# Layer-0 attention with the softmax division moved to the read-out, and an earlier first read-out in the experts

**Profiler page.** The page is one execution under the profiler, slowest core; times in us unless marked ns, Lnnn a source line. Parts: engine busy times, 40 slices in busy tenths (PEclk is TensorE's granted clock), DMA queues, the critical chain, the costliest instruction groups (busy, mean ns, idle before and its releaser), DMA issues. The chain is left out here.

```text
span 7384.8 us, 151886 instructions
## 1 busy us (share of the span) xinstructions
PE 6849.5 (93%) x47456; PEld 4249.4 (58%) x47456; DVE 5365.9 (73%) x12955; ACT 4035.2 (55%) x9389; POOL 3717.6 (50%) x2394
## 2 busy tenths in 40 slices
PE   8699998989999999999999999999999998439999
PEld 5477775655555555554554554554555545338888
DVE  5599995667767767776776776777777765438888
ACT  2499992215665665665665665665665663024444
POOL 5111102215665665665665665666666665455553
PEclk9799999979999999999999999999999999769999
DMA  8534326851021021011012012012011004512221
GB/s 245 131 73 91 70 65 213 255 163 25 13 59 33 13 54 39 12 46 45 15 42 48 15 37 53 12 37 56 12 31 43 5 5 131 158 44 60 64 59 31
DMA packets 385430, 480.29 MB, mean 65 GB/s; under 512 B 64064, under 2 KB 341810, under 8 KB 380663
## 3 DMA queue, kind: packets, MB, share of 16 engines
q1 hardware_dynamic: 361991, 429.57, 22.6%
q0 software_dynamic: 22640, 40.75, 1.9%
HBM read 301.23 MB, written 188.86 MB: 66 GB/s over the span
## 5 line engine op out<-in xcount | busy, mean ns | idle before, releaser
L1418 DVE TENSOR_REDUCE a_tops<-a_ps 128x1 f32<-128x448 f32 x5600 | 3087.3, 613 | 1160.4 <-PE a_ps L1314 1138.5
L1548 POOL TENSOR_TENSOR a_added<-a_P 128x896 f32<-128x896 f32 x1344 | 2800.2, 2103 | 1776.4 <-ACT a_P L1524 1776.4
L1524 ACT ACTIVATE a_P<-a_ps 128x448 f32<-128x448 f32 (+1 forms) x5600 | 2656.5, 547 | 1806.6 <-PE a_ps L1387 1784.2
L1387 PE MATMUL a_ps<-a_qp,a_kp 98*128 98x448 f32 (+1 forms) x5600 | 2187.4, 396 | 34.0 <-ACT a_P L1524 23.1
L1314 PE MATMUL a_ps<-a_kp,a_qp 96*128 96x448 f32 x4704 | 1744.9, 381 | 0.6
L1387 PEld LDWEIGHTS a_ps<-a_qp,a_kp 98*128 98x128 f32 (+1 forms) x5600 | 1038.9, 187 | 1178.8 <-ACT a_P L1524 579.7
L1340 PE MATMUL a_ps<-a_P,a_vt 128*32 128x448 f32 (+1 forms) x11200 | 1327.6, 546 | 0.0
L1314 PEld LDWEIGHTS a_ps<-a_kp,a_qp 96*128 96x128 f32 x4704 | 879.7, 187 | 234.7 <-DVE a_tops L1418 145.7
L1356 PE MATMUL a_ps<-a_added,a_ones 128*32 128x448 f32 x5376 | 645.2, 552 | 0.0
L1340 PEld LDWEIGHTS a_ps<-a_P,a_vt 128*32 128x32 f32 (+1 forms) x11200 | 289.2, 109 | 510.9 <-issue 379.1
L682 ACT ACTIVATE n_P<-n_sm,n_mx 112x280 f32<-112x280 f32 x896 | 468.1, 522 | 96.9 <-DVE n_mx L629 96.7
(11 more groups left out here) (196 smaller groups left out, 7860.4 us busy)
## 6 DMA issues: line engine op xcount, KB each, us to landing
a_qp<-scratch_q SPq DMA_DIRECT2D x168, 224.0 KB, 3.8
a_hk<-scratch_k SPq DMA_DIRECT2D x84, 392.0 KB, 6.2
a_kp<-scratch_k SPq DMA_DIRECT2D x96, 320.0 KB, 5.0
scratch_t<-o_ts SPq DMA_DIRECT2D x56, 448.0 KB, 5.5
n_vt<-scratch_vw SPq DMA_DIRECT2D x64, 343.0 KB
e_w<-in_w SPq DMA_DIRECT2D x16, 1024.0 KB, 6.8
scratch_vw<-p_vs SPq DMA_DIRECT2D x56, 224.0 KB
scratch_y0T<-n_yT SPq DMA_DIRECT2D x32, 392.0 KB
```

The lines of the kernel that those rows point to most:

```text
L1387: pe.matmul(PS[0:rows_of(t), i_s % 3, 0:GW], kp[0:98, hh, 128 * t:128 * t + rows_of(t)], qp[0:98, hh, GW * j:GW * j + GW], start=True, sto ...
L1418: dve.tensor_reduce(tops[0:rows_of(t), slot, k:k + 1], PS[0:rows_of(t), bank, 0:GW], AX_X, ALU.max).then_inc(topped, 1)
L1524: act.activation(P[0:rows_of(t), (2 * n + pair) % (2 * RING), hh % 2, :], PS[0:rows_of(t), (4 * n + hh) % 3, 0:GW], ACT.Exp).then_inc(expe ...
L1548: pool.tensor_tensor(added2[:, a % 6, :, :], P[:, (2 * n + pair) % (2 * RING), :, :], P[:, (2 * n + 2 + pair) % (2 * RING), :, :], ALU.add ...
```

**Starting point.**

| what | value |
|---|---|
| profiled execution, its own time | 7386.59 us |
| its span | 7384.8 us |
| TensorE busy over the span | 6849.5 us (93%) |
| VectorE busy over the span | 5365.9 us (73%) |
| ScalarE busy over the span | 4035.2 us (55%) |
| 600 to 700 us (layer-0 attention): PE, DVE, ACT busy | 95.09, 94.35, 94.38 us, granted clock 0.98 |
| 800 to 900 us (layer-0 attention): PE, DVE, ACT busy | 94.04, 89.89, 89.18 us, granted clock 0.93 |
| last exponential of the layer-0 attention starts at | 1120.0 us |
| 6900 to 7000 us (experts): PE, DVE, ACT busy | 93.46, 89.51, 43.20 us, granted clock 1.00 |

**Task.**

```python
# layer 0: 8 heads, each query sees a 7x7 window of keys
attn = einsum('bhijc,bhikjlc->bhijkl', q, k_win) + bias
attn = softmax(attn.reshape(B, nh, H, W, K * K), axis=-1)
out  = einsum('bhijkl,bhikjld->bhijd', attn, v_win)
x = x + (out @ Wp + bp)
# layer 1: full attention (not touched), then 8 experts, 1960 slots each
hmid = relu(einsum('ecd,edf->ecf', buf, w1) + b1)
ybuf = einsum('ecf,efd->ecd', hmid, w2) + b2
y = nan_to_num(ybuf[idx, pos] * (prb * kept), nan=0.0, posinf=10000.0, neginf=-10000.0)
```

**Change tried.** In layer 0's attention P is no longer multiplied with the inverted sums. VectorE inverts the four sums of a block in one instruction, spreads them to a tile of 112 x 128, TensorE transposes that tile into the output bank behind the value product, and VectorE copies it to SBUF and multiplies it in at the read-out. TensorE's turning of P now waits for the exponential alone. The copy of the turned chunks of every fourth head goes from ScalarE to VectorE. VectorE's order for a block n is now read-out of n-4, inversion for n-1, maxima of n, copy for n-2; before, it was read-out of n-4, maxima of n, normalisation of n-1.

In the experts the normalisation is cut in two. The first half (statistics, variance plus epsilon) stays where it was; the read-out of the group's first tile now comes next, ahead of the second half (wait for ScalarE's root, reciprocal, normalised tiles).

```diff
@@ -575,9 +578,14 @@
             def turn(it, n):
                 for hh in range(4):
                     m = 4 * n + hh
-                    since(pe, copied, it, U, bank_free_at(m) + 1)
+                    held = it * U + bank_free_at(m)
+                    if held >= 0:
+                        if held % 4 == 3:
+                            pe.wait_ge(last_copied, held // 4 + 1)
+                        else:
+                            pe.wait_ge(copied, 3 * (held // 4) + held % 4 + 1)
                     pe.matmul(PS[0:TT, turn_bank(m), 384:384 + TT], idn[:, :], idn[:, :], start=True, stop=True)
-                    pe.wait_ge(normed, it * U + m + 1)
+                    pe.wait_ge(exped, it * U + m + 1)
                     for c, k0 in enumerate(CHUNK_FROM):
                         last = pe.transpose(PS[0:CHUNK, turn_bank(m), TT * c:TT * c + TT], P[:, m % RP, k0:k0 + CHUNK],
                                             idn[:, :])
@@ -585,7 +593,8 @@
 
             def mix(it, n):
                 rb, tc = divmod(n, COL_BLOCKS)
-                pe.wait_ge(copied, it * U + 4 * n + 4)
+                pe.wait_ge(copied, 3 * (it * NBLK + n + 1))
+                pe.wait_ge(last_copied, it * NBLK + n + 1)
                 if tc == 0:
                     pe.wait_ge(v_loaded[rb % 2], it * (2 * NV) + (rb // 2 + 1) * NV)
                 since(pe, out_read, it, NBLK, n)
@@ -593,7 +602,8 @@
                     for hh in range(4):
                         last = pe.matmul(PS[32 * hh:32 * hh + 32, OUT, 0:TT], vt[:, rb % 2, tc, c, 32 * hh:32 * hh + 32],
                                          PTs[:, (4 * n + hh) % 8, TT * c:TT * c + TT], start=(c == 0), stop=(c == 2))
-                last.then_inc(mixed, 1)
+                pe.wait_ge(widened, it * NBLK + n + 1)
+                pe.transpose(PS[:, OUT, 128:128 + TT], wide[:, n % 4, :], idn[:, :]).then_inc(mixed, 1)
 
             def body(it, first):
                 for n in range(NBLK):
@@ -630,22 +640,32 @@
                                              scale=1.0, scalar=3.0e38, op0=ALU.add, op1=ALU.min,
                                              accum_out=mx[:, m % 8:m % 8 + 1]).then_inc(maxed, 1)
 
-            def normalise(it, n, pair):
-                m = 4 * n + 2 * pair
-                dve.wait_ge(exped, it * U + m + 2)
-                dve.reciprocal(rc[:, m % 8:m % 8 + 2], rs[:, m % 8:m % 8 + 2]).then_inc(inverted, 1)
-                dve.wait_ge(inverted, it * (U // 2) + m // 2 + 1)
-                for k in (m, m + 1):
-                    dve.tensor_scalar(P[:, k % RP, :], P[:, k % RP, :], rc[:, k % 8:k % 8 + 1], None, ALU.mult)\
-                       .then_inc(normed, 1)
+            def invert(it, n):
+
+                dve.wait_ge(exped, it * U + 4 * n + 4)
+                dve.reciprocal(rc[:, n % 2, :], rs[:, 4 * (n % 2):4 * (n % 2) + 4]).then_inc(inverted, 1)
+                dve.wait_ge(inverted, it * NBLK + n + 1)
+                since(dve, mixed, it, NBLK, n - 3)
+                dve.tensor_copy(wide[:, n % 4, :].rearrange("p (h d) -> p h d", h=4),
+                                rc[:, n % 2, :].unsqueeze(2).to_broadcast([TT, 4, 32])).then_inc(widened, 1)
+
+            def copy_last(it, n):
+
+                m = 4 * n + 3
+                dve.wait_ge(turned, it * U + m + 1)
+                since(dve, mixed, it, NBLK, n - 1)
+                dve.tensor_copy(PTs[:, m % 8, :], PS[0:CHUNK, turn_bank(m), 0:3 * TT]).then_inc(last_copied, 1)
 
             def read_out(it, n):
                 rb, tc = divmod(n, COL_BLOCKS)
                 dve.wait_ge(mixed, it * NBLK + n + 1)
+                dve.tensor_copy(scales[:, :], PS[:, OUT, 128:128 + TT]).then_inc(scales_read, 1)
                 if tc == 0:
                     since(dve, stored, it, 4 * 16, 16 * (rb - 3))
-                dve.tensor_copy(yT[:, 14 * W * rb:14 * W * (rb + 1)].rearrange("p (i c) -> p i c", c=W)[:, :, 8 * tc:8 * tc + 8],
-                                PS[:, OUT, 0:TT].rearrange("p (i s) -> p i s", s=SUB)).then_inc(out_read, 1)
+                dve.wait_ge(scales_read, it * NBLK + n + 1)
+                dve.tensor_tensor(yT[:, 14 * W * rb:14 * W * (rb + 1)].rearrange("p (i c) -> p i c", c=W)[:, :, 8 * tc:8 * tc + 8],
+                                  PS[:, OUT, 0:TT].rearrange("p (i s) -> p i s", s=SUB),
+                                  scales[:, :].rearrange("p (i s) -> p i s", s=SUB), ALU.mult).then_inc(out_read, 1)
 
             def body(it, first, fresh):
                 for n in range(NBLK):
@@ -655,24 +675,27 @@
                         read_out(it, n - 4)
                     elif not first:
                         read_out(it - 1, NBLK - 4 + n)
+                    if n >= 1:
+                        invert(it, n - 1)
+                    elif not first:
+                        invert(it - 1, NBLK - 1)
                     maxima(it, n)
-                    if n >= 1:
-                        normalise(it, n - 1, 0)
+                    if n >= 2:
+                        copy_last(it, n - 2)
                     elif not first:
-                        normalise(it - 1, NBLK - 1, 0)
-                    if n >= 1:
-                        normalise(it, n - 1, 1)
-                    elif not first:
-                        normalise(it - 1, NBLK - 1, 1)
+                        copy_last(it - 1, NBLK - 2 + n)
 
             dve.memset(qn[:, :, :], 0.0).then_inc(zeroed, 1)
             dve.memset(vt[0:14, :, :, 2, :], 0.0).then_inc(padded, 1)
             for it in range(ITS):
                 body(it, it == 0, it % B == 0)
-            for pair in range(2):
-                normalise(ITS - 1, NBLK - 1, pair)
-            for n in range(NBLK - 4, NBLK):
-                read_out(ITS - 1, n)
+            invert(ITS - 1, NBLK - 1)
+            read_out(ITS - 1, NBLK - 4)
+            copy_last(ITS - 1, NBLK - 2)
+            read_out(ITS - 1, NBLK - 3)
+            copy_last(ITS - 1, NBLK - 1)
+            read_out(ITS - 1, NBLK - 2)
+            read_out(ITS - 1, NBLK - 1)
 
         @block.scalar
         def _(act):
@@ -692,6 +715,8 @@
                 for n in range(NBLK):
                     for hh in range(4):
                         exponential(it, 4 * n + hh)
+                        if hh == 3:
+                            continue
                         if n >= 2:
                             copy_turned(it, 4 * n - 8 + hh)
                         elif not first:
@@ -700,7 +725,8 @@
             for it in range(ITS):
                 body(it, it == 0)
             for m in range(U - 8, U):
-                copy_turned(ITS - 1, m)
+                if m % 4 < 3:
+                    copy_turned(ITS - 1, m)
 
     nc.clear_and_free_semaphores(sems)
     nc.all_engine_barrier()
@@ -2168,7 +2194,7 @@
                 dve.wait_ge(loaded[p], (i + 1) * 64)
                 dve.tensor_copy(tok[:, p, :], tab[:, p, :, 0]).then_inc(told, 1)
 
-            def normalise(ch, e, p, g):
+            def spread_of(ch, e, p, g):
 
                 tiles = range(4 * g, min(4 * g + 4, ST))
                 for t in tiles:
@@ -2181,8 +2207,15 @@
                 for t in tiles:
                     last = dve.bn_aggr(mv[0:size(t), t, :], stats[0:size(t), t, :])
                 ch.after(last)
-                inverse_root(dve, ch, rstd[:, 4 * g:tiles[-1] + 1], mv[:, 4 * g:tiles[-1] + 1, 1], 1e-5,
-                             spread, rooted, e * SG + g + 1)
+                roots = rstd[:, 4 * g:tiles[-1] + 1]
+                dve.tensor_scalar(roots, mv[:, 4 * g:tiles[-1] + 1, 1], 1e-5, None, ALU.add).then_inc(spread, 1)
+
+            def normalise(ch, e, p, g):
+
+                tiles = range(4 * g, min(4 * g + 4, ST))
+                roots = rstd[:, 4 * g:tiles[-1] + 1]
+                dve.wait_ge(rooted, e * SG + g + 1)
+                ch.after(dve.reciprocal(roots, roots))
                 for t in tiles:
                     s = size(t)
                     if g >= 1 or not isinstance(e, int) or e >= 1:
@@ -2239,17 +2272,21 @@
                         low_of_turned(e, g + 1)
                     elif more:
                         low_of_turned(e + 1, 0)
+                    tiles = range(4 * g, min(4 * g + 4, ST))
+                    if g < SG - 2:
+                        spread_of(ch, e, p, g + 2)
+                    elif more:
+                        spread_of(ch, e + 1, 1 - p, g + 2 - SG)
+                    scale(tiles[0])
                     if g < SG - 2:
                         normalise(ch, e, p, g + 2)
                     elif more:
                         normalise(ch, e + 1, 1 - p, g + 2 - SG)
                     if g == 0 and more:
                         tell(i + p, 1 - p)
-                    tiles = range(4 * g, min(4 * g + 4, ST))
-                    for t in tiles:
+                    for t in tiles[1:]:
                         scale(t)
-                        if t > tiles[0]:
```

(11 more changed lines are left out.)

**After the run.** Run time went up by 1.5%.

The changed kernel takes 7495.73 us (median of 4 runs, 7492.24 to 7498.17) against 7384.23 us. The ratio is 1.0148, with a 95% interval of 1.013 to 1.0165.

A forecast was written before the change was run, and what follows sets the result against it. It took a ring through VectorE's inversion and ScalarE's exponentials to bound the layer-0 attention at about 4.1 us a block. 7384 + 100 (attention) - 19 (experts) = 7465 us, range 7405 to 7525 us.

The forecast's parts named there:

- The forecast's ring of 4.1 us: Layer-0 attention: last exponential of n-1, inversion, spreading copy, first maximum, exponentials of n close a loop of about 4.1 us a block.
- The attention's loss: Layer-0 attention: 224 x 0.4 = 90 us more, and perhaps 10 us where passes meet.
- the subtraction of 3.70 us: Layer-0 attention: a block takes about 4.1 us against 3.70, so 224 x 0.4 = 90 us more.
- the meeting of passes: Layer-0 attention, where passes meet: perhaps 10 us more.
- 620 us over 671 heads: Layer-0 attention before, 500 to 1120 us: 0.925 us a head, 3.70 us a block, pass-end waits and lower clock included.
- two passes over P: Layer-0 attention: work VectorE was said to lose, so that by sums of work a block would shrink.
- By sums of work: Layer-0 attention: ScalarE left with 4 x 0.51 + 3 x 0.35 = 3.1 us a block, so a block would shrink.
- its other way out: Layer-0 attention: ring hides in slack, blocks 3.1 to 3.3 us, gain some 110 us, 7255 us; faster by over 0.2%: 0.10.
- The experts' gain: Experts: about half of TensorE's wait for the first read-out is won, 32 x 0.6 = 19 us.
- only half of TensorE's wait for the first read-out would go: Experts: wait cost 28.8 us in 22 groups, 1.3 us each; second read-out no earlier, so about half is won.
- Both terms: Layer-0 attention's 100 us more and the experts' 19 us less.

**Why the time rose, and where the forecast was right and wrong.**

**The main cause is the place of the inversion in VectorE's order: moving it back gives 110 of the 111.5 us.** In the changed kernel VectorE inverts the sums of block n-1 and spreads them before it takes the maxima of block n. All that waits for the first maximum, ScalarE's exponentials and over them TensorE's turning, then comes later by these two instructions, and the next inversion comes behind it again. A block took 4.07 us in the trace, against 3.42 us before. With the inversion moved behind the maxima and nothing else changed, the kernel took 7385.5 us instead of 7495.7 and the attention 859.8 us instead of 969.2: 0.34 us in each of 224 blocks, 76 us, and 33 us in what lies outside the blocks at full clock. Doubling the spreading copy in front of the maxima cost 100 us, 31 of them by its own time and the rest where GpSimd's casts held it up; doubling it behind the maxima cost 4 us, within the scatter. The other two parts of the change nearly cancel: 31 us more in the attention, and 24 to 33 us less in the experts.

**The forecast's ring of 4.1 us: the size was right, the path nearly.** The forecast ran it through ScalarE: 3.2 us from the first exponential of a block to the end of the fourth, and 0.95 us for reciprocal, spreading copy, maximum and hand-overs. Measured, ScalarE stands idle 0.91 us and the block is 4.07 us. But in the steady blocks the inversion did not wait for the fourth exponential. It started 0.19 us behind the read-out ahead of it, as it does where nothing is waited for, and 0.08 us or more behind the end of the fourth exponential's accumulator read, where a real wait ended in 0.03 us. The path that closed last was transpose of the scales, read-out, inversion, spreading copy, maximum, exponential, copy, turning of the fourth head, value product, transpose: 4.07 us. The forecast had said of TensorE and the rest of VectorE only that they fit into 4.1 us. The ring that it drew comes to about 4.02 us by the trace, so that the two agree so closely is chance; both hold the inversion ahead of the maximum, and so the forecast of what this order costs holds for either. Which ring closes last is read from the timeline; no run opened one and left the other.

**The attention's loss was sized too small, 100 us against 140.1.** The failing step is the subtraction of 3.70 us, the mean of a block before, from 4.1 us. The mean holds passes' ends, hold-ups by GpSimd and stretches at the lower clock; the ring's 4.1 us were of a block at full clock with none of these. The forecast put 10 us in their place, for the meeting of passes. Like against like it is 4.07 - 3.42 = 0.65 us, times 224 = 146 us. What lies outside the full-clock blocks hardly changed, 63 us before and 58 after, and 146 less 5.5 is the 140 us. The meeting of passes did not get dearer: the seven blocks there took 5.11 to 5.14 us before and 4.07 to 5.21 us after. Two small slips of the forecast changed nothing: 620 us over 671 heads are 0.924 us, not 0.925, and VectorE loses one multiplication of each head's P, not two passes over P.

**The work saved did not shorten the block.** By sums of work the forecast had ScalarE at 3.1 us a block, and its other way out was blocks of 3.1 to 3.3 us if no ring held them. With the inversion behind the maxima they took 3.73 us, above the 3.42 of before although ScalarE has a copy less and VectorE no longer passes over P. The reason, read from the timeline, is a ring that was there before the change too. These are rows of the timeline of the kernel with only the experts changed, whose attention is that of before:

```profile
1051.75 0.78 PE L594 MATMUL n_ps<-n_PTs,n_vt 98*32 98x112 f32 x24
...
1052.47 0.40 PE L571 MATMUL n_ps<-n_kp,n_qp 16*112 16x280 f32 x4
...
1053.00 0.45 DVE L629 CUSTOM_DVE_ANT_0 n_sm<-n_ps,n_bias 112x280 f32<-112x280 f32 x1
...
1053.13 0.45 ACT L689 ACTIVATE n_PTs<-n_ps 98x336 f32<-98x336 f32 x1
...
1053.49 0.53 ACT L682 ACTIVATE n_P<-n_sm,n_mx 112x280 f32<-112x280 f32 x1
...
1054.02 0.43 ACT L689 ACTIVATE n_PTs<-n_ps 98x336 f32<-98x336 f32 x1
...
1054.50 0.45 PE L579 MATMUL n_ps<-n_idn 112*112 112x112 f32 x2
...
1055.17 0.58 PE L594 MATMUL n_ps<-n_PTs,n_vt 98*32 98x112 f32 x15
```

Scores to maximum 0.53, to exponential 0.49, to copy 0.53, to the turning of the fourth head 0.48, to the value product 0.67, and from there to the next scores 0.72 us: 3.42 us, the whole block. ScalarE alone was nearly as full: its copy at 1053.13 is followed by the exponential 0.36 us later, where the other three pairs of a block are 0.33 us apart, so without this ring its four exponentials and four copies would have taken 3.39 us. The dropped multiplication of P is in neither, and the moved copy is in ScalarE's order only, so the ring kept the block long. The transpose of the inverted sums is in the ring, with 0.25 us; with inversion and read-out both behind the maxima the block was 3.70 us and TensorE busy for 99 of 100 us.

So what remains of the loss without the inversion ahead of the maxima, 859.8 - 829.1 = 31 us of attention, is two things. Blocks at full clock are 0.31 us longer, 69 us in all, which is put down to the work added to TensorE and to the read-out; what lies outside them is 39 us less, 24 against 63 us. That this sum of hand-overs, and not TensorE's fullness, sets the 3.70 us is read from the timeline and was not isolated by a run. No run had the transpose alone taken out.

**The experts' gain was probably sized too small: 19 us against 24 us with only the experts changed (interval 14 to 30 us, so 19 us is not excluded) and 28 to 33 us in the two profiles.** The failing step is that only half of TensorE's wait for the first read-out would go, because the second read-out comes no earlier. The wait fell from 38.3 us to 8.0 us, far below half. Before, all of it was at the third tile of a group; after, 1.8 us are left there and 6.2 us have moved to the fourth tile, which waits for the second read-out. So with the first read-out early the third tile mostly starts on time, and by its end the second read-out has mostly been made.

Both terms were too small and of opposite sign, so they offset one another in part, which is luck: the sum, 7465 us, came within 31 us of 7495.7. What remains is the attention's 40 us less the 5 to 14 us of the experts.

**What to carry to other kernels.**

Before moving an instruction in an in-order engine, write down the rings: from an instruction of block n through its releasers, over all engines, to the same instruction of block n+1. In these runs the longest ring set the block though ScalarE stood idle for 0.91 us of 4.07 in it. A copy added outside the ring cost nothing that could be measured. The same copy inside it cost 0.14 us a block, the time by which it put off the next instruction (its own duration is 0.23 us), and more where something held it up. Look at rings that nearly tie: the forecast wrote down one, and another was 0.05 us longer. Take all terms of such a comparison from blocks in the same condition, here two neighbouring blocks at full clock, and carry what lies outside (pass ends, low clock) as a term of its own.

**What the runs showed of the hardware that was not expected.**

A short VectorE copy from SBUF to SBUF took up to twelve times its length while GpSimd cast the queries and keys in SBUF. In the changed kernel 27 of the 224 spreading copies took 0.44 us or more, and each of them ran beside such a cast. These are the durations (min/median/max ns), and one of the long ones:

```profile
L649 DVE COPY n_wide<-n_rc x224: 226/227/2766, 289.6 to 1257.3; 112x128 f32<-112x128 f32 x112
```

```profile
399.81 1.61 POOL L549 CAST n_qp<-n_qn 128x784 fp32r<-128x784 f32 x1 [26.92 <-PE n_ps L574]
...
400.06 1.45 DVE L649 COPY n_wide<-n_rc 112x128 f32<-112x128 f32 x1
...
401.36 2.22 POOL L552 CAST n_kp<-n_kn 128x1120 fp32r<-128x1120 f32 x1
401.42 0.44 DVE L639 CUSTOM_DVE_ANT_0 n_sm<-n_ps,n_bias 112x280 f32<-112x280 f32 x1
...
401.90 0.53 ACT L705 ACTIVATE n_P<-n_sm,n_mx 112x280 f32<-112x280 f32 x1 [2.13 <-DVE n_mx L639]
...
402.91 0.45 PE L587 MATMUL n_ps<-n_idn 112*112 112x112 f32 x2 [1.63 <-ACT n_PTs L712]
```

The copy starts 0.25 us into the first cast and ends 0.09 us behind it. The maximum at 401.42, which reads PSUM and one tile of SBUF, keeps its 0.44 us while the next cast runs. The Trainium skill (SBUF — State Buffer, section "SBUF: two separate sides") says that VectorE and GpSimd share a pair of ports as an exclusive lock for the whole instruction, for VectorE's part when it works in a perf mode with two ports, as a copy of fp32 within SBUF does, or has two inputs in SBUF; the one who comes second "fully blocks". This trace agrees for the copy, 1.45 us instead of 0.23.

The kernel before was held up too, in the multiplication of P that the change dropped, 0.36 us as a rule and up to 2.35 us:

```profile
L639 DVE TENSOR_SCALAR n_P<-n_P,n_rc x896: 352/365/2349, 294.4 to 1121.1; 112x280 f32<-112x280 f32 x180
```

The hold-up is then paid a second time, through TensorE's clock. Between 300 and 1250 us of the changed kernel the granted clock fell to 0.50 in 14 stretches, and 13 of them began 3 to 5 us behind the start of such a long copy. After TensorE had stood still for 1.63 us, up to 402.91, the granted clock fell, 0.69 in the microsecond from 404 and 0.50 from 405 on, and came back between 414 and 415 us:

```profile
404.00:405.00 1.00, 1.00 (x21) 0.53 (x12) 0.45 (x2) 1.00 (x5) 0.00 (x0) 0.69 0.06 16
405.00:406.00 1.00, 1.00 (x8) 0.86 (x5) 0.93 (x7) 0.06 (x1) 0.00 (x0) 0.50 0.00 0
...
414.00:415.00 1.00, 1.00 (x8) 0.85 (x6) 0.00 (x0) 1.00 (x5) 0.00 (x0) 0.70 0.00 0
415.00:416.00 1.00, 1.00 (x30) 0.72 (x29) 0.51 (x1) 0.45 (x2) 0.00 (x0) 1.00 0.00 0
```

For some 10 us TensorE worked at 1.2 GHz instead of 2.4, in which the value products of two blocks lie 409.15 to 415.00, 5.85 us, apart instead of 4.07. With the spreading copy doubled in the ring the clock over 320 to 1080 us was 0.90 and the attention 1064.7 us; with 56 of the 64 casts left out, so that passes 2 to 8 computed with the queries and keys of the first, it was 1.00 and 946.3 us. The Trainium skill (TensorE: Matmul & The Clock Gate, section "What's actually happening") puts the lower level down to how busy TensorE has been recently; the trace agrees in the order of events, idle first, then 0.50.
